# Splitting expert weights inside the first routing stage: from GpSimd to TensorE and ScalarE, with three experts split later

## The edit

It touches the first routing stage and the first three tiles of the first expert stage; the second layer keeps GpSimd for its low halves. Pieces of experts 0 to 4 (20 pieces) stay in the routing stage. There the low half is formed in PSUM: TensorE multiplies the float32 piece by the float32 identity and adds the high half times the negative float16 identity, in two banks of 512 columns; ScalarE copies both banks into the float16 low half. TensorE does 8 pieces ahead of the count and divides the other 12 over the 16 groups of the table. A float32 buffer is free for the next load once TensorE has read it. The 12 pieces of experts 5 to 7 are loaded in the expert stage through six buffers laid over the spent x; ScalarE makes four high halves and VectorE four low halves at the end of each of the steps 0, 1 and 2, and TensorE waits for all twelve in step 3.

```diff
@@ -1150,7 +1150,7 @@
 class ExpertWeights:
-    def __init__(self, nc, ctx, tag, w_up, w_down, width):
+    def __init__(self, nc, ctx, tag, w_up, w_down, width, late_experts=None):
         def half(name, shape):
             return ctx.enter_context(nc.sbuf_tensor(f"{tag}_{name}", shape, F16))
@@ -1161,6 +1161,12 @@
                      for e in range(E)
                      for cut, source, count, size in ((self.up, w_up, DB, width), (self.down, w_down, blocks, D))
                      for b in range(0, count, CUT // size)]
+        self.early = len(self.jobs) if late_experts is None else len(self.jobs) // E * (E - late_experts)
+LATE = 3
 def most_tiles(k):
@@ -1252,13 +1258,14 @@
         self.TABLE = ps("TABLE", [P, columns])
         self.hot_ready, self.hot_used = sem("hot_ready"), sem("hot_used")
-    def tensor(self, pe):
+    def tensor(self, pe, between=lambda g: None):
         for g in range(self.count // GROUP):
             pe.wait_ge(self.hot_ready, g + 1)
             for i in range(GROUP):
                 last = pe.matmul(self.TABLE[:], self.hot_low[g % 2][:, i, :], self.hot_high[g % 2][:, i, :],
                                  start=(g == 0 and i == 0), stop=(g == self.count // GROUP - 1 and i == GROUP - 1))
             last.then_inc(self.hot_used, 1)
+            between(g)
     def vector(self, dve, link, mem, slot):
         columns = self.routed.columns
@@ -1335,12 +1342,38 @@
         raw = [sb(f"raw{a}", [P, CUT]) for a in range(RAWS)]
         raw_loaded = [sem(f"raw_loaded{a}") for a in range(RAWS)]
         cut_high, cut_low = sem("cut_high"), sem("cut_low")
+        minus_ready, rest_done, rest_read = sem("minus_ready"), sem("rest_done"), sem("rest_read")
+        on_tensor = decide is top_experts
+        if on_tensor:
+            minus = sb("minus_ident", [P, P], F16)
+            REST = [ps(f"REST{a}", [P, CUT // 2]) for a in range(4)]
         rest = decide(mem, sem, sb, ps, logits, routed, gates_ready)
         block = ctx.enter_context(nc.Block())
-        jobs = weights.jobs
+        jobs = weights.jobs[:weights.early]
         def blocks_of_raw(n):
             return raw[n % RAWS][:].rearrange("p (b c) -> p b c", c=jobs[n][4])
+        def half(n, ap, h):
+            return ap.rearrange("p b c -> p (b c)")[:, h * (CUT // 2):(h + 1) * (CUT // 2)]
+        def rest_of(pe, n):
+            cut, source, e, blocks, size = jobs[n]
+            pe.wait_ge(cut_high, n + 1)
+            after(pe, rest_read, n - 1)
+            for h in range(2):
+                bank = REST[(2 * n + h) % 4]
+                pe.matmul(bank, mem.ident, half(n, blocks_of_raw(n), h), start=True, stop=False)
+                last = pe.matmul(bank, minus[:], half(n, cut.hi[:, e, blocks, :], h), start=False, stop=True)
+            last.then_inc(rest_done, 1)
+        def rest_to_low(act, n):
+            cut, source, e, blocks, size = jobs[n]
+            act.wait_ge(rest_done, n + 1)
+            for h in range(2):
+                last = act.activation(half(n, cut.lo[:, e, blocks, :], h), REST[(2 * n + h) % 4], ACT.Copy)
+            last.then_inc(rest_read, 1)
         def cut_lo(eng, n):
             cut, source, e, blocks, size = jobs[n]
@@ -1351,27 +1384,36 @@
         @block.sync
         def _(sp):
             for n, (cut, source, e, blocks, size) in enumerate(jobs):
-                after(sp, cut_low, n + 1 - RAWS)
+                after(sp, rest_done if on_tensor else cut_low, n + 1 - RAWS)
                 sp.dma_start(blocks_of_raw(n), source[:, blocks, e, :]).then_inc(raw_loaded[n % RAWS], 16)
         @block.gpsimd
         def _(pool):
-            for n in range(len(jobs)):
-                cut_lo(pool, n)
+            if not on_tensor:
+                for n in range(len(jobs)):
+                    cut_lo(pool, n)
         @block.tensor
         def _(pe):
-            rest["tensor"](pe)
+            if on_tensor:
+                pe.wait_ge(minus_ready, 1)
+            rest["tensor"](pe, lambda n: rest_of(pe, n))
         @block.scalar
         def _(act):
             rest["scalar"](act)
+            if on_tensor:
+                act.activation(minus[:], mem.ident16[:], ACT.Copy, scale=-1.0).then_inc(minus_ready, 1)
             for n, (cut, source, e, blocks, size) in enumerate(jobs):
                 act.wait_ge(raw_loaded[n % RAWS], 16 * (n // RAWS + 1))
                 act.activation(cut.hi[:, e, blocks, :], blocks_of_raw(n), ACT.Copy).then_inc(cut_high, 1)
-                if n == min(len(jobs), 21) - 1:
+                if on_tensor and n:
+                    rest_to_low(act, n - 1)
+                if n == min(len(jobs), 14) - 1:
                     act.wait_ge(gates_ready, 1)
                     act.dma_start(x_gates, mem.x[:]).then_inc(gates_stored, 16)
+            if on_tensor:
+                rest_to_low(act, len(jobs) - 1)
             act.wait_ge(gates_stored, 16)
         @block.vector
@@ -1437,10 +1479,16 @@
     BEFORE, TILES = ps("BEFORE", [P, NB, E]), ps("TILES", [P, NB, E])
     chain, chosen_done, counted = sem("chain"), sem("chosen_done"), sem("counted")
-    def tensor(pe):
+    def tensor(pe, piece):
+        pieces = 4 * (E - LATE)
+        first = 8
+        for n in range(first):
+            piece(n)
         pe.wait_ge(chosen_done, 1)
         count_rows(pe, mem, chosen, BEFORE, TILES).then_inc(counted, 1)
-        table.tensor(pe)
+        groups = table.count // GROUP
+        share = [first + (pieces - first) * g // groups for g in range(groups + 1)]
+        table.tensor(pe, lambda g: [piece(n) for n in range(share[g], share[g + 1])])
     def vector(dve):
         link = chained(dve, chain)
@@ -1584,6 +1632,11 @@
         MB = weights.width // P
         G = MB // 2
         NT, TB, RING = routed.tiles, RT // P, 4
+        late, LR = weights.jobs[weights.early:], 6
+        spent = mem.x[:].rearrange("p b d -> p (b d)")
+        raw = [spent[:, CUT * a:CUT * (a + 1)] for a in range(LR)]
+        raw_loaded = [sem(f"raw_loaded{a}") for a in range(LR if late else 0)]
+        late_high, late_low = sem("late_high"), sem("late_low")
         rows = [sb(f"rows{u}", [P, TB, XW]) for u in range(RING)]
         gate = [sb(f"gate{u}", [P, TB, 1]) for u in range(RING)]
         xT = [parts(sb, f"xT{u}", [P, DB, RT]) for u in range(2)]
@@ -1612,6 +1665,18 @@
             for u in range(3):
                 step(NT - 3 + u, NT // RING, u, 2 - u)
+        def late_at(s):
+            return range(len(late) * s // 3, len(late) * (s + 1) // 3) if s in (0, 1, 2) else ()
+        def late_raw(n):
+            return raw[n % LR].rearrange("p (b c) -> p b c", c=late[n][4])
+        @block.sync
+        def _(sp):
+            for n, (cut, source, e, blocks, size) in enumerate(late):
+                after(sp, late_low, n + 1 - LR)
+                sp.dma_start(late_raw(n), source[:, blocks, e, :]).then_inc(raw_loaded[n % LR], 16)
         def expert_of(eng, s):
             return eng.value_load(routed.expert[0:1, bass.ds(s, 1)], min_val=0, max_val=E - 1)
@@ -1681,6 +1746,8 @@
             def step(s, k, u, more):
                 if more >= 2:
                     transpose(s + 2, k + (u + 2) // RING, (u + 2) % RING)
+                if isinstance(s, int) and s == 3 and late:
+                    pe.wait_ge(late_low, len(late))
                 if more >= 1:
                     hidden(s + 1, (u + 1) % RING)
                 output(s, u)
@@ -1712,6 +1779,11 @@
                     x_hi(s + 2, (u + 2) % RING)
                 if more >= 1:
                     h_hi(s + 1, (u + 1) % RING)
+                if isinstance(s, int):
+                    for n in late_at(s):
+                        cut, source, e, blocks, size = late[n]
+                        act.wait_ge(raw_loaded[n % LR], 16 * (n // LR + 1))
+                        act.activation(cut.hi[:, e, blocks, :], late_raw(n), ACT.Copy).then_inc(late_high, 1)
             x_hi(0, 0)
             x_hi(1, 1)
@@ -1747,6 +1819,12 @@
                 for t in range(TB):
                     done = dve.tensor_scalar(y[u][:, t, :], YB[:, t, 0:D], gate[u][:, t, :], None, ALU.mult)
                 done.then_inc(y_ready, 1)
+                if isinstance(s, int):
+                    for n in late_at(s):
+                        cut, source, e, blocks, size = late[n]
+                        after(dve, late_high, n + 1)
+                        dve.tensor_tensor(cut.lo[:, e, blocks, :], late_raw(n), cut.hi[:, e, blocks, :], ALU.subtract)\
+                            .then_inc(late_low, 1)
             for s in range(2):
                 take_gate(s, s)
@@ -2243,7 +2321,8 @@
                     before()
                     router_logits(nc, mem, f"l{n}", w_router, x_kept, logits)
                 weights = ExpertWeights(nc, kept, f"L{n}", w_up.rearrange("e (b p) h -> p b e h", p=P),
-                                        w_down.rearrange("e (b p) d -> p b e d", p=P), width)
```

(2 more changed lines are left out.)

## The program it belongs to

```python
B, S, D = (2, 1024, 256); H = 1024; E = 8; K = 4
router_logits = jnp.einsum('bsd,de->bse', x, router_w)
routing_weights = jax.nn.softmax(router_logits, axis=-1)
topk_weights, topk_indices = jax.lax.top_k(routing_weights, K)
topk_weights = topk_weights / jnp.sum(topk_weights, axis=-1, keepdims=True)
h = jnp.einsum('bsd,edh->bseh', x, up_w)
h = jax.nn.gelu(h)
expert_outputs = jnp.einsum('bseh,ehd->bsed', h, down_w)
gathered = jnp.take_along_axis(expert_outputs, topk_indices[:, :, :, None], axis=2)
output = jnp.sum(topk_weights[:, :, :, None] * gathered, axis=2)
```

## The kernel as it stood

| What | Value |
|---|---|
| median of three runs | 2911.26 us |
| time of the profiled execution | 2912.08 us |
| its span | 2910.2 us |
| mean granted clock of TensorE | 0.827 |
| busy share over the span: TensorE, VectorE, ScalarE, GpSimd | 71%, 63%, 38%, 45% |
| first routing stage, VectorE: from its first instruction to its last | 940.62 to 1077.26 us |
| 128x1024 high half on ScalarE (L1371) | 1056 to 1057 ns |
| 128x1024 low half on GpSimd (L1348) | 2115 to 4166 ns, median 2122 to 2134 |
| 128x512 evicted from PSUM on ScalarE (L1698) | 597 ns |
| 128x512 low half on VectorE (L1731) | 692 ns |
| one group of 8 table matmuls at a granted clock of 0.50 (L1259) | 1.13 us |
| VectorE busy in 945 to 1060 us | 113.7 of 115 us |

### Its profile

One profiled execution on the slowest core, in us unless ns is written; L12 is line 12 of the kernel. 1 busy time (PEld: TensorE's weight loads), 2 busy tenths in 40 slices (PEclk: granted clock), 3 DMA queues, 4 the chain that ended last, 5 costly groups with the idle time before them and its releaser, 6 DMA issues. The chain is left out here.

```text
span 2910.2 us, 60971 instructions
## 1 busy us (share of the span) xinstructions
PE 2064.0 (71%) x21300; PEld 1659.6 (57%) x21301; DVE 1844.6 (63%) x3189; ACT 1111.6 (38%) x1834; POOL 1322.8 (45%) x1126
## 2 busy tenths in 40 slices
PE   5666666578775039999999999667667877314772
PEld 3444444356554029989999999556545655203661
DVE  6989998488884984444444444367658888575334
ACT  2333332355552314444444444244345555201330
POOL 4554554354542834455455455322145454322663
PEclk7677676699996559999999999879979898556896
DMA  2000000100002712332332332310010000431335
GB/s 63 16 22 14 14 22 8 33 16 11 11 7 75 239 50 40 50 51 46 50 50 47 50 51 46 57 42 0 3 38 12 11 11 4 133 100 30 60 62 134
DMA packets 107611, 129.44 MB, mean 44 GB/s; under 512 B 10688, under 2 KB 97088, under 8 KB 107520
## 3 DMA queue, kind: packets, MB, share of 16 engines
q0 software_dynamic: 36096, 50.08, 10.6%
q1 hardware_dynamic: 62624, 68.94, 7.6%
q10 hardware_dynamic: 8800, 9.18, 1.0%
HBM read 81.76 MB, written 46.41 MB: 44 GB/s over the span
## 5 line engine op out<-in xcount | busy, mean ns | idle before, releaser
L1638 POOL DMA_INDIRECT x_kept<-L_y,L_token x188 | 327.2, 1741 | 426.9 <-DVE L_gate L1737 279.1
L1731 DVE TENSOR_TENSOR L_hT_lo<-L_h,L_hT_hi 128x512 f16<-128x512 f32 x330 | 228.4, 692 | 254.7 <-ACT L_hT_hi L1708 254.7
L219 PE MATMUL L_HB<-L_xT_hi,L_up_hi 128*128 128x256 f16 x1320 | 367.8, 279 | 1.4 <-issue 1.4
L220 PE MATMUL L_HB<-L_xT_lo,L_up_hi 128*128 128x256 f16 x1320 | 367.4, 278 | 0.0
L221 PE MATMUL L_HB<-L_xT_hi,L_up_lo 128*128 128x256 f16 x1320 | 366.6, 278 | 0.0
L219 PE MATMUL L_YB<-L_down_hi,L_hT_hi 128*128 x1320 | 359.8, 273 | 2.7 <-DVE L_y L1748 2.5
L221 PE MATMUL L_YB<-L_down_hi,L_hT_lo 128*128 x1320 | 359.8, 273 | 0.0
L220 PE MATMUL L_YB<-L_down_lo,L_hT_hi 128*128 x1320 | 359.8, 273 | 0.0
L1628 POOL DMA_INDIRECT L_rows<-gated_rows,L_token x188 | 187.7, 998 | 191.1 <-SPq L1581 134.4
L1698 ACT ACTIVATE L_xT_hi<-L_XB 128x512 f16<-128x512 f32 x94 | 56.1, 597 | 556.2 <-PE L_XB L1652 457.8
L1748 DVE TENSOR_SCALAR L_y<-L_YB,L_gate 128x256 f32<-128x256 f32 x188 | 82.4, 480 | 273.7 <-PE L_YB L221 266.8
(11 more groups left out here) (442 smaller groups left out, 6310.7 us busy)
## 6 DMA issues: line engine op xcount, KB each, us to landing
gated_rows<-L_x ACTq DMA_DIRECT2D x2, 4224.0 KB, 17.5
x_kept<-L_x SPq DMA_DIRECT2D x2, 4096.0 KB, 14.6
r_raw<-in_L_ffn_up_w SPq DMA_DIRECT2D x16, 512.0 KB, 3.9
r_raw<-in_L_ffn_down_w SPq DMA_DIRECT2D x16, 512.0 KB, 4.3
n_x<-x_kept SPq DMA_DIRECT2D x32, 256.0 KB, 2.8
r_raw<-in_L_ffn_W SPq DMA_DIRECT2D x16, 512.0 KB, 3.8
ga_xt<-in_xT SPq DMA_DIRECT2D x16, 256.0 KB, 2.8
ga_xb<-in_x SPq DMA_DIRECT2D x16, 256.0 KB, 2.8
```

The lines of the kernel that those rows point to most:

```text
L219: pe.matmul(out, s_hi, m_hi, start=start, stop=False)
L220: pe.matmul(out, s_hi, m_lo, start=False, stop=False)
L1638: pool.indirect_dma_start(x_rows, token(s, t), y[s % RING][:, t, :], None, compute_op=ALU.add).then_inc(added, 16)
L1731: dve.tensor_tensor(hT[u % 2].lo[:, 2 * g:2 * g + 2, :], h32[g % 2][:], high, ALU.subtract)\
```

## Timing with the edit

The edit saved 0.97% of the run time.

The changed kernel takes 2884.24 us (median of four runs, 2881.64 to 2886.32) against 2912.20 us (four runs, 2909.58 to 2915.13). The ratio is 0.9903 with a 95% interval of 0.9886 to 0.9920: 28 us faster. The profiled execution took 2886.32 us, with a span of 2884.5 us where that of before was 2910.2 us, so the two traces differ by 25.7 us.

The account below looks back on a forecast made before the run. The prediction took the first routing stage to be bound by VectorE, slowed while GpSimd works. From 2911 us it took 30 us saved there and added 4 us for loads, giving 2885 us, stated as 2886 us, between 2868 and 2905 us.

Parts of the forecast that it names:

- GpSimd's low halves stretch VectorE's instructions, and removing them is worth about 50 us: First routing stage: without GpSimd's 32 low halves every slowed VectorE instruction returns to its short form, some 50 us over the chain.
- The term of 20 us for the table: First groups of the table in the first routing stage: VectorE's shorter instructions save 20 us.
- the one of 18 us for the slot numbers: Slot numbers in the first routing stage: VectorE's shorter instructions save 18 us.
- 13 us were forecast: First routing stage, ahead of and at the count: VectorE's shorter instructions save about 13 us.
- Eight pieces ahead of the count bring VectorE back at 974 us instead of 964 us: First routing stage: TensorE's eight pieces put the count at about 972 us; VectorE resumes near 974 us instead of 964.11 us.
- The cost of a piece: TensorE, first routing stage: a piece costs about 4.4 us at granted clock 0.50 and 2.2 us at full clock.
- forecast pace of 2.8 to 3.2 us a piece: Ahead of the count: loads and ScalarE feed TensorE's eight pieces every 2.8 to 3.2 us.
- the float32 matmul of 256 columns that was said to take about 1.0 us: TensorE: such a matmul takes about 1.0 us at granted clock 0.50, the reading behind the cost of a piece.
- The groups of the table go at 3.24 us although TensorE has 0.75 piece a group: Table in the first routing stage: 16 groups of 3.24 us (52 us), each holding 0.75 piece and eight table matmuls.
- The routing stage saves 30 us: First routing stage: the chain ends near 1047 us instead of 1077 us, saving about 30 us.
- The expert stage loses 4 us, as ScalarE and VectorE have room beside TensorE: First three expert tiles: twelve pieces fit in ScalarE's and VectorE's room; 4 us allowed for loads competing with the first gathers.
- The strongest way to the other side: TensorE stays at 1.2 GHz, count at 985 us, groups take 70 us, first tiles lose 10 us: about 2918 us.

## Afterwards

### Why the prediction was right, and which of its terms were not

The main cause: VectorE's chain in the first routing stage (softmax, rank, slot numbers, table of tokens) was slowed by GpSimd's work beside it, and the change ended that. With 32 subtractions put back on GpSimd on data nobody reads, and nothing else altered, the kernel went from 2884 us to 2921.5 us and the chain from 95.3 us to 134.8 us; before the change it was 136.6 us. (A piece, below, is 128x1024 weights; a group is one of the 16 steps in which the table is built.)

- *GpSimd's low halves stretch VectorE's instructions, and removing them is worth about 50 us.* Right in cause and near in size: it was 54.6 us. Slot numbers fell from 38.0 to 12.1 us and the table from 75.2 to 54.8 us, 46.3 us together. The term of 20 us for the table was right; the one of 18 us for the slot numbers was too small (25.9 us): eight scans over 32 elements alone fell from 6.88 us to 1.04 us. The instructions ahead of the count took 15.2 us instead of 23.5 us, which is 8.3 us where 13 us were forecast, and that saving ended in the wait ahead of the count.
- The Trainium skill, page "SBUF — State Buffer", section "Who interferes with whom", says that VectorE and GpSimd share one pair of SBUF ports as an exclusive lock, taken by VectorE instructions with two SBUF inputs against a GpSimd instruction that reads SBUF, and by its two-port modes, and not by a reduce. The traces agree: beside GpSimd a multiply of two SBUF tensors took 2.29 us instead of 0.43 us, 1.86 us longer and so by less than one GpSimd instruction (2.12 us), while a reduce and an addition with one operand in PSUM kept 0.42 us.
- *Eight pieces ahead of the count bring VectorE back at 974 us instead of 964 us.* The mechanism was right: VectorE had the count at 971.8 us and had idled for 13.3 us. Measured from the start of the stage the give-back was 4.9 us, where the forecast was 10 us. The cost of a piece was well estimated (forecast 4.4 us at the lower clock and 2.2 us at the higher; the first piece took 4.4 us, the later ones about 2.2 us of TensorE's time), and with TensorE at a granted clock of 1.00 from 954 us on, the eight pieces took 22.2 us with their waits, at the fast end of the forecast pace of 2.8 to 3.2 us a piece. The reading behind it was loose: the float32 matmul of 256 columns that was said to take about 1.0 us lasts 1.22 us in its row, and 1.01 us is the distance to the start of the next one. With four pieces ahead of the count the wait was 2.6 us and the kernel took 2876.0 us.
- *The groups of the table go at 3.24 us although TensorE has 0.75 piece a group.* Right: 3.24 us each, at granted clocks of 0.88 to 1.00 from 1000 us on, and at 0.50 and 0.76 in the two stretches of 10 us ahead of it. With all 24 remaining pieces there (no postponement) VectorE waited 13.2 us for TensorE inside the table and the chain took 111.6 us, so that term did have an edge.
- *The routing stage saves 30 us.* It saved 41.4 us: the terms (18 and 20 us saved, 10 us given back) add up to 28 us, the slot numbers gave 7.9 us more, and the count cost 5 us less.
- *The expert stage loses 4 us, as ScalarE and VectorE have room beside TensorE.* This step failed: up to the result of tile 3 it lost 16.8 us. Room in the sum over a tile was not the question. The last four late halves are made only after the result of tile 2, and TensorE stood in front of the up product of the next step until they were there: 5.9 us idle, then about 5.5 us at a granted clock of 0.50 (matmuls 0.21 us apart instead of 0.11 us), half of which is loss. That is 8.7 of the 8.8 us by which tile 3 was late. With the wait moved behind that step's down product, tile 3 took 10.9 us instead of 19.7 us and the kernel 2878.0 us. The loads beside the first gathers cost 3.4 us, shown by holding them back (4.4 us from gather to transposition instead of 7.8 us). Tile 2 lost 2.9 us: in its step TensorE waited 2.2 us for gathered rows. The gather of these rows stood behind scatters that took 2.35 and 1.92 us where the first one took 1.62 us before, and the rows landed beside the second lot of loads. How the 2.9 us divide between the two was not tried. The remaining 1.3 us lie between the end of the chain and the first gather, where ScalarE still copied the last piece.
- *The strongest way to the other side was a TensorE that stays at 1.2 GHz.* It did not come: TensorE worked on the pieces without long gaps from 948.5 us and was at the higher clock from about 954 us.

The forecast of 2886 us lies 2 us from the measured 2884.2 us by luck, because two misses cancel: 11 us more saved in the routing stage, 13 us more given back in the first tiles. The stage itself begins between 940.2 and 945.9 us in seven traces (before, after and five of the variants), and the part behind the layer is 3.9 us shorter after the change, of which 2.5 us lie in the second layer's routing stage and 2.0 us in its tiles, for reasons that no run tried. So no term below about 4 us can be read from the total; such terms are read from the stage.

### What to carry to other kernels

Where a long chain of small VectorE instructions sets a stage, compare the lengths of equal instructions beside a busy and beside an idle GpSimd before anything else: of this chain, which looked busy throughout, 40% was such lengthening (54.6 of 136.6 us). Work moved to another stage is not free because the engines have room there; look for the one wait that all of it hangs on, put that wait where the data is first needed, and count the lower clock behind an idle TensorE. When a new job is put in front of a dependent step, count what it delays: moving four pieces from ahead of the count to beside the table was worth 8.6 us of the same chain.

The second layer's routing stage, where GpSimd still makes the low halves, has the same signature. In the kernel before, one pass of VectorE's search there (from one comparison with the count to the next) takes 10.5 us beside GpSimd's last low halves, which end at 2565.1 us, and 5.0 us behind them:

```profile
2557.89 0.18 DVE L1532 TENSOR_SCALAR r_enough<-r_TOT 128x24 uint32<-128x24 f32 x1 [0.71 <-PE r_TOT L1502]
...
2568.37 0.18 DVE L1532 TENSOR_SCALAR r_enough<-r_TOT 128x24 uint32<-128x24 f32 x1 [0.72 <-PE r_TOT L1502]
...
2573.40 0.18 DVE L1532 TENSOR_SCALAR r_enough<-r_TOT 128x24 uint32<-128x24 f32 x1 [0.72 <-PE r_TOT L1502]
```

Four such distances are long, so by these rows about 22 us more may lie there (an estimate, four times 5.4 us); no run tried it.

### What the runs showed of the hardware that was not expected

- Very small VectorE instructions can be lengthened by as many microseconds as large ones: before the change a cast of 128x8 took 1.97 us beside GpSimd, and 0.17 us in the changed kernel, and eight scans of 128x32 took 6.88 us and 1.04 us.
- The influence goes both ways, but less in this direction: of GpSimd's 32 subtractions put back, the shortest took 2118 ns, the median one 2158 ns and the longest 4207 ns; a few were held up, most were not.
- Six float32 weight loads of 512 KB each beside the first gathers raised the gathers' median landing from 2.7 us to 5.8 us.
